# The first batch of a low-rank-adapted layer, split into a base product run during the weight load and a rank-8 correction added later

## The chip, the cores and the metric

The kernel is one program on one core of a Trainium2 chip. The metric is the device time of one execution in microseconds (us), from launch to finish. Before the change the median of three runs is 311.65 us (311.59 to 313.95).

## What is computed

Eight batches of 1024 tokens by 512 features, `x`, and eight condition vectors `cond_1024`. From each condition vector a small network makes two 512 by 8 factors; their product is added to a base matrix, and each batch is multiplied by its own matrix. An FFN with weights and activations rounded to fp8 follows, scaled by the maximum over all tokens.

```python
ae = _layernorm(ada_emb, ln_g, ln_b)
h = gelu(ae @ w1 + b1, approximate=False)
xw = h @ w2 + b2                       # w2: 512 x 8192
x_a, x_b = jnp.split(xw, 2, axis=-1)   # each -> (b, 512, 8)
layer = base_layer[None] + einsum('bdr,bkr->bdk', x_a, x_b)
y = x + einsum('btc,bco->bto', x, layer)
# then: x + (fp8(y * y_scale) @ fp8(weight * w_scale).T * unscale + bias)
```

The maximum of |y| over everything is needed before the FFN can start, so the program has two halves: all layer products, then all FFN products.

## The kernel before, in words

Features lie on the 128 partitions (`KC` = 4 chunks of 128), tokens along the free axis in two halves of `N` = 512. `y` holds all eight batches in SBUF: a batch's tokens are loaded into `y[:, b]` and overwritten by its result. While it is empty, `y` also holds w2: sixteen slices of 1 MB (`w2_slice`, two per product), and w1 and the condition in `y[:, 7]`.

**Load phase.** SyncE's queue (L242 to L275) issues, in order: condition, w1, four small columns, b2, the 16 slices of w2 (four in flight: slice n waits for slice n-4), the first half of batch 0's tokens (after the first w2 product is done with `y[:, 0]`), the base matrix, the second half of batch 0, batch 1 and so on. TensorE computes the condition's hidden vector h (L753, L760), then eight "products" of h with a pair of w2 slices (L781, 8 fp32 matmuls with 32 stationary columns each, two instructions per matmul in the trace), with one matmul for b2 per side (L789), and after each side of four products `finish_factors` (L768) spreads the result to the factor stacks `a_stack` and `b_stack`.

**A batch** (`batch`, on each engine). Full precision is had by splitting: ScalarE rounds to fp32r (`part_hi` L390, `layer_hi` L408), VectorE takes the remainder (`part_lo` L538, `layer_lo` L555), and TensorE does three products, hi*hi, hi*lo and lo*hi (`x_layer`, L835: 48 matmuls of 128x512 per half of the tokens, 96 per batch). The batch's own matrix is made by `layer` (L813, 8 matmuls) and `sum_layer` (L548: plus `base_sb`, to whose diagonal GpSimd has added the identity, L350). ScalarE moves results to `y` (`keep_y`, L400), VectorE takes their maximum (`max_y`, L581) and forms the remainder of the next tokens. Batch 0 is written out, batches 1 to 6 run in a loop of two, batch 7 is written out. Behind batch 0 come the steps for the FFN's weights (maximum L596, scale L599 to L603, scaling by ScalarE L442, rounding by VectorE L653 to L659). Each engine works strictly in the order of its program; semaphores tie them.

`keep_clock` (L799) is eight matmuls whose results are not used, between the first `layer` and the first `x_layer`.

## Time and profile before

| | |
|---|---|
| median of 3 runs | 311.65 us |
| the profiled execution, its own time | 311.75 us |
| its span, first to last instruction | 309.7 us |
| TensorE busy | 280.4 us (91%) |
| VectorE busy | 181.8 us (59%) |
| ScalarE busy | 131.5 us (42%) |
| GpSimd busy | 33.8 us (11%) |
| mean granted TensorE clock | 0.976 |
| chain that ended last | TensorE 78%, DMA 15%, VectorE 2% |

All stretches below are in us from the start of the span. What lies outside the span is 311.75 - 309.7 = 2.05 us. "Granted clock" is the share of TensorE's full clock: 1.00 is 2.4 GHz, 0.50 is 1.2 GHz. The chain is followed back from the last instruction to what released each step.

### The profile page before, as it was taken

To read this page: it belongs to the slowest core of one execution; us is meant where nothing else is said; L and a number is where in the kernel's file an instruction comes from. 1 tells how busy PE (TensorE), PEld (TensorE's weight loads), DVE (VectorE), ACT (ScalarE), POOL (GpSimd) and SP (SyncE) were. 2 spreads that over 40 slices of the span, in tenths; PEclk is the share of its full clock that TensorE was granted. 3 is DMA by queue.
4 is the path that set the end of the run, shared out by engine and by line. 5 is a ranking of instruction groups with operands and counts; after the bars stand their busy time and mean duration, and the time that the engine had idled before them with its cause. 6 is when DMAs were issued, how large, how long until landed. Compare 5 with 4: busy or idle time off the path is not lost.

```text
span 309.7 us, 3357 instructions
## 1 busy us (share of the span) xinstructions
PE 280.4 (91%) x1297; PEld 194.9 (63%) x1303; DVE 181.8 (59%) x172; ACT 131.5 (42%) x116; POOL 33.8 (11%) x40
## 2 busy tenths in 40 slices
PE   0289966999999999999999999999999999999990
PEld 0282311688888888888888888888888544444440
DVE  2100031886796755746747738728733896999662
ACT  3000103434544515525424434433521679766661
POOL 1300000300000000000000000000000037992000
PEclk9999976999999999999999999999999999999996
DMA  6999999999949994000000000000295859999997
GB/s 202 422 424 423 422 415 398 439 423 430 430 129 469 389 288 139 0 0 0 0 0 0 0 0 0 0 0 0 93 364 222 306 144 234 276 260 261 383 421 293
DMA packets 11514, 70.46 MB, mean 227 GB/s; under 512 B 1760, under 2 KB 1760, under 8 KB 7024
## 3 DMA queue, kind: packets, MB, share of 16 engines
q1 hardware_dynamic: 9200, 61.93, 50.8%
q0 software_dynamic: 2304, 8.39, 11.7%
q8 instruction: 7, 0.11, 0.1%
q14 instruction: 3, 0.02, 0.0%
HBM read 53.53 MB, written 25.17 MB: 254 GB/s over the span
## 4 chain that ended last, share of the span: by engine, by line
PE 78%; DMA 15%; DVE 2%; SPq 1%; ACT 1%; issue 1%; DVEq 0%
PE ps L835 56%; PE ps L878 18%; DMA y<-in_w 10%; DMA y<-in_x 4%; PE ps L813 3%; DVE part_lo L538 1%; PE ps L865 1%; ACT part_hi L390 1%; PE ps L799 1%; SPq L246 1%; DVE resid_b L702 0%; ACT y L464 0%; SPq L249 0%; DVE b_stack L527 0%; DVE tile_max L570 0%
## 5 line engine op out<-in xcount | busy, mean ns | idle before, releaser
L835 PE MATMUL ps<-part_hi,layer_hi 128*128 128x512 f32 x256 | 99.8, 390 | 0.0
L835 PE MATMUL ps<-part_lo,layer_hi 128*128 128x512 f32 x256 | 99.7, 389 | 0.0
L835 PE MATMUL ps<-part_hi,layer_lo 128*128 128x512 f32 x256 | 99.6, 389 | 0.0
L581 DVE TENSOR_REDUCE tile_max<-y (+1 forms) x31 | 37.7, 1216 | 47.3 <-ACT y L400 47.3
L878 PE MATMUL ps<-y,w_q 128*128 128x512 bf16 x250 | 57.7, 387 | 0.5
L835 PEld LDWEIGHTS ps<-part_hi,layer_hi 128*128 128x128 f32 x256 | 48.1, 188 | 10.3 <-issue 0.4
L835 PEld LDWEIGHTS ps<-part_hi,layer_lo 128*128 128x128 f32 x256 | 48.1, 188 | 10.1
L835 PEld LDWEIGHTS ps<-part_lo,layer_hi 128*128 128x128 f32 x256 | 48.1, 188 | 9.6
L390 ACT ACTIVATE part_hi<-y 128x2048 fp32r (+1 forms) x16 | 30.6, 1914 | 43.7 <-PE ps L835 31.4
L878 PEld LDWEIGHTS ps<-y,w_q 128*128 128x128 bf16 x256 | 24.2, 96 | 33.7 <-DVE y L691 0.7
L538 DVE TENSOR_TENSOR part_lo<-y,part_hi 128x2048 fp32r<-128x2048 f32 x16 | 36.6, 2287 | 12.2 <-ACT part_hi L390 11.8
L400 ACT ACTIVATE y<-ps 128x1024 f32 (+1 forms) x31 | 31.4, 1014 | 20.2 <-PE ps L835 20.2
L464 ACT ACTIVATE y<-ps,bias_col,sc 128x1024 bf16<-128x1024 f32 (+1 forms) x29 | 33.4, 1181 | 11.9 <-PE ps L878 11.9
L408 ACT ACTIVATE layer_hi<-layer_sum 128x1024 fp32r<-128x1024 f32 x15 | 15.9, 1062 | 50.4 <-PE ps L835 48.5
L555 DVE TENSOR_TENSOR layer_lo<-layer_sum,layer_hi 128x1024 fp32r<-128x1024 f32 x15 | 18.3, 1222 | 14.5 <-ACT layer_hi L408 14.5
L781 PE MATMUL ps<-y,h_spread 128*32 128x512 f32 x128 | 20.6, 792 | 5.6 <-DMA y<-in_w 4.3
L362 POOL DMA_DIRECT2D out<-first_ffn x4 | 5.4, 1347 | 183.7 <-ACT first_ffn L464 183.7
L362 POOL DMA_DIRECT2D out<-y x12 | 20.9, 1873 | 1.9 <-ACT y L464 1.9
L691 DVE TENSOR_SCALAR y<-y 128x2048 int32<-128x2048 int16 (+3 forms) x16 | 19.3, 1227 | 2.8 <-ACT y L453 2.4
L548 DVE TENSOR_TENSOR layer_sum<-ps,base_sb 128x1024 f32<-128x1024 f32 x15 | 17.6, 1215 | 0.0
L781 PEld LDWEIGHTS ps<-y,h_spread 128*32 128x32 f32 x128 | 4.6, 135 | 19.7 <-issue 17.5
L683 DVE TENSOR_SCALAR y<-y,sc 128x2048 f32<-128x2048 f32 (+3 forms) x10 | 13.9, 1386 | 0.0
(83 smaller groups left out, 128.4 us busy)
## 6 DMA issues: line engine op xcount, KB each, us to landing
y<-in_w SPq DMA_DIRECT2D x18, 1024.0 KB, 9.9
y<-in_x SPq DMA_DIRECT2D x7, 2048.0 KB, 9.7
out<-y POOLq DMA_DIRECT2D x12, 512.0 KB, 7.9
resid_a<-in_x SPq DMA_DIRECT2D x4, 1024.0 KB, 6.1
resid_b<-in_x SPq DMA_DIRECT2D x4, 1024.0 KB, 7.7
out<-resid_a SPq DMA_DIRECT2D x8, 512.0 KB, 8.8
out<-resid_b SPq DMA_DIRECT2D x7, 512.0 KB, 6.1
y<-in_x SPq DMA_DIRECT2D x2, 1024.0 KB, 15.3
```

Source lines behind the costliest of these rows:

```text
L362: pool.dma_start(out[t, :, j, :], ffn(t)[:, j, :], accum_op=ALU.add).then_inc(added_by_dma, 16)
L390: act.activation(part_hi[h][:, :, :], y[:, b, :, N * h:N * (h + 1)], ACT.Copy).then_inc(x_hi, 1)
L400: act.activation(y[:, b, 2 * g:2 * g + 2, N * h:N * (h + 1)], ps[:, bank:bank + 2, :], ACT.Copy, scale=KEPT_DOWN).then_inc(y_kept, 1)
L464: act.activation(ffn(t)[:, j, cols], ps[:, 2 * j:2 * j + 2, :].rearrange("p a n -> p (a n)")[:, cols], ACT.Identity, bias=bias_col[:, j:j ...
L538: dve.tensor_tensor(part_lo[h][:, :, :], y[:, b, :, N * h:N * (h + 1)], part_hi[h][:, :, :].bitcast(f32), ALU.subtract).then_inc(x_lo, 1)
L548: dve.tensor_tensor(layer_sum[g][:, :, :], sum_banks(bank), base_sb[:, :, D // 2 * g:D // 2 * (g + 1)], ALU.add).then_inc(layer_summed, 1)
L555: dve.tensor_tensor(layer_lo[:, :, D // 2 * g:D // 2 * (g + 1)], layer_sum[g][:, :, :], layer_hi[:, :, D // 2 * g:D // 2 * (g + 1)].bitcas ...
L581: dve.tensor_reduce(tile_max[:, at:at + 1] if isinstance(b, int) else tile_max[:, bass.ds(at, 1)], src, AX.XY, ALU.max, apply_absolute_val ...
L691: dve.tensor_scalar(at.bitcast(i32), high_half(at), HALF_AND_MORE, TO_STEPS_OF_16, ALU.add, ALU.add)\
L781: last = pe.matmul(ps[QUAD * tile:QUAD * (tile + 1), PRODUCT_BANK + side, :], h_spread[:, chunk, r, :], w2_slice(2 * n + tile % 2)[:, chun ...
L835: last = pe.matmul(ps[:, first_bank + c, :], w_part, x_part[h][:, k, :], start=(k == 0 and w_part is w_hi and x_part is part_hi), stop=(k ...
L878: return pe.matmul(ps[:, 2 * j + h, :], w_q[:, k, P * j:P * (j + 1)], q(t, k, h), start=start, stop=stop)
```

## The change

Batch 0 is taken out of the common scheme.

- SyncE's queue loads the base matrix and the first half of batch 0 ahead of w1, the second half of batch 0 behind the second slice of w2, and the first half of batch 1 ahead of the last two slices of w2; the second half of batch 1 and the FFN's weights follow. Slices of w2 live one batch further up in `y` (`w2_slice`), the last two in `y[:, 2]`. Slice 12 now waits for `spread_ready` (h is done) and `rank_mask_ready`.
- TensorE multiplies batch 0 by base + identity directly (`base_mm`). The first half of the tokens is done in three groups of 12 matmuls around the computation of h, and 12 for the diagonal blocks, before the w2 products; the second half (`second_half`, 12 matmuls per output chunk) is put between the w2 products and the factors.
- The rank-8 part of batch 0 is two thin products: x times the A factor (`turn_across`, 4 matmuls of 256 columns, and `ranks`, 12 matmuls per half), and that times the B factor (`add_lowrank`, 4 matmuls per half). For the second half of the tokens it accumulates on the base product in PSUM; for the first half VectorE adds it to `y` during batch 1.
- h is computed with w1 as the moving operand: 4 matmuls of 32x512 and 4 of 128x8, in place of 16 of 128x8.
- The common scheme starts at batch 1 (`layer(1, 4)`, batches 1 and 2 written out, the loop over 3 to 6). `keep_clock` is gone. VectorE's maxima of batch 0 are taken in batch 2; the scale of the FFN's weights is formed between batches 1 and 2, and their rounding is behind batch 2.

```diff
-            return y[:, n // 2, 2 * (n % 2):2 * (n % 2) + 2, :].rearrange("p a (k n) -> p (a k) n", n=N)
+            home = n // 2 + 1 if n < SLICES - 2 else 2
+            return y[:, home, 2 * (n % 2):2 * (n % 2) + 2, :].rearrange("p a (k n) -> p (a k) n", n=N)
...
             sp.dma_start(cond_sb, cond).then_inc(cond_in, 16)
+            sp.dma_start(base_sb[:, :, :], base).then_inc(base_in, 16)
+            sp.dma_start(y[:, 0, :, 0:N], x[0, :, :, 0:N]).then_inc(x_in[0], 16)
...
-            for n in range(4, SLICES):
-                sp.wait_ge(w2_in[n % 4], 16 * (n // 4))
+            for n in range(SLICES):
+                if n >= 4:
+                    sp.wait_ge(w2_in[n % 4], 16 * (n // 4))
+                if n == SLICES - 4:
+                    sp.wait_ge(spread_ready, 1)
+                    sp.wait_ge(rank_mask_ready, 1)
                 if n == SLICES - 2:
-                    sp.wait_ge(spread_ready, 1)
+                    sp.wait_ge(w2_used, 1)
+                    sp.dma_start(y[:, 1, :, 0:N], x[1, :, :, 0:N]).then_inc(x_in[1], 16)
...
+                    sp.wait_ge(w2_used, 2)
                 sp.dma_start(w2_slice(n), w2_from(n)).then_inc(w2_in[n % 4], 16)
-            sp.wait_ge(w2_used, 1)
-            sp.dma_start(y[:, 0, :, 0:N], x[0, :, :, 0:N]).then_inc(x_in[0], 16)
...
+                    sp.dma_start(y[:, 0, :, N:T], x[0, :, :, N:T]).then_inc(x0_in, 16)
...
             def load_x(b, par, before):
...
+            sp.dma_start(w_stage, w).then_inc(w_in, 16)
             sp.wait_ge(w2_used, PAIRS)
-            sp.dma_start(w_stage, w).then_inc(w_in, 16)
+            sp.wait_ge(ranks_mm, HALVES)
...
                                pattern=[[-1, P]], channel_multiplier=1).then_inc(consts, 1)
+            pool.wait_ge(layer_lo_ready, 2)
+            pool.wait_ge(consts, 4)
+            for k in range(KC):
...
+                act.activation(layer_hi[:, :, cols], base_sb[:, :, cols], ACT.Copy).then_inc(layer_hi_ready, 1)
+            act.wait_ge(x_in[0], 16)
+            act.activation(part_hi[0][:, :, :], y[:, 0, :, 0:N], ACT.Copy).then_inc(x_hi, 1)
+            for k in range(KC):
+                act.wait_ge(base_ready, k + 1)
+                act.activation(layer_hi[:, k, P * k:P * (k + 1)], base_sb[:, k, P * k:P * (k + 1)], ACT.Copy)\
+                    .then_inc(diag_hi_ready, 1)
+            act.wait_ge(h_parts_mm, 1)
+            act.activation(h_parts, ps[:, PARTS_BANK, :], ACT.Copy).then_inc(h_parts_kept, 1)
             for m in range(KC):
                 act.wait_ge(h_sum, KC)
+                act.wait_ge(small_in, 16 * 4)
                 act.activation(h_t[:, m, :], ps_h[:, B * m:B * (m + 1)], ACT.Gelu,
                                bias=b1_col[:, m:m + 1]).then_inc(h_ready, 1)
...
+            for g in range(2):
+                keep_y(0, 0, g, 0)
             keep_product(0)
             act.wait_ge(factor_mm, STACKS)
             act.activation(a_stack[:, :, :], ps[:, FACTOR_BANK[0]:FACTOR_BANK[0] + STACKS, :], ACT.Copy)\
                 .then_inc(stack_hi, 1)
-            split_x(0, 0, 0)
+            act.wait_ge(across_mm, 1)
+            act.activation(across[:, :, :, :].rearrange("p k j n -> p (k j n)"),
+                           ps[:, ACROSS_BANK:ACROSS_BANK + 2, :].rearrange("p a n -> p (a n)"), ACT.Copy)\
+                .then_inc(across_kept, 1)
+            def ranks_high(h):
...
             act.activation(layer_hi[:, :, P:2 * P], layer_sum[0][:, :, P:2 * P], ACT.Copy).then_inc(layer_hi_ready, 1)
-            split_layer(0, 1)
-            batch(0, 0)
+            split_layer(1, 1)
+            act.wait_ge(lowrank_mm, 1)
+            for g in range(2):
+                keep_y(0, 1, g, 0)
+            batch(1, 1)
             act.wait_ge(w_scale_ready, 1)
             act.activation(w_stage, w_stage, ACT.Copy, scale=w_scale).then_inc(w_scaled, 1)
-            with act.Fori(0, (B - 2) // 2) as i:
-                batch(2 * i + 1, 1)
...
+                dve.wait_ge(diag_hi_ready, k + 1)
+                at = slice(P * k, P * (k + 1))
+                dve.tensor_tensor(layer_lo[:, k, at], base_sb[:, k, at], layer_hi[:, k, at].bitcast(f32), ALU.subtract)\
+                    .then_inc(diag_lo_ready, 1)
             dve.wait_ge(h_ready, KC)
             dve.wait_ge(spread_zero, 1)
             for r in range(PER_TILE):
-                last = dve.tensor_copy(h_spread[:, :, r, B * r:B * (r + 1)], h_t[:, :, :])
+                last = dve.tensor_copy(h_spread[:, :, r, B * r:B * (r + 1)], h_t)
             last.then_inc(spread_ready, 1)
             dve.wait_ge(consts, 6)
...
-                    weight_scale()
+                if isinstance(b, int) and b == 1:
+                    add_lowrank()
+                    weight_max()
+                if isinstance(b, int) and b == 2:
+                    dve.wait_ge(lowrank_added, 2)
...
+            split_x(0, 1)
             dve.wait_ge(stack_hi, 1)
             for q in (1, 3):
                 last = stack_low(a_stack, slice(0, STACKS), slice(FACTOR_BANK[0], FACTOR_BANK[0] + STACKS),
                                  QUAD * q, QUAD)
             then(last)
+            dve.wait_ge(rank_mask_ready, 1)
             own_rows(0)
-            split_x(0, 0)
+            dve.wait_ge(across_mm, 1)
...
+                dve.wait_ge(ranks_hi, h + 1)
+                for q in (1, 3):
+                    at = token_ranks[QUAD * q:QUAD * (q + 1), h, :]
+                    last = dve.tensor_tensor(at, ps[QUAD * q:QUAD * (q + 1), RANKS_BANK + h, :], at.bitcast(f32),
+                                             ALU.subtract)
+                last.then_inc(ranks_ready, 1)
+            ranks_low(0)
+            split_x(1, 0)
+            ranks_low(1)
             for s in range(STACKS):
                 dve.wait_ge(stack_hi, 1 + s + 1)
                 stack_low(b_stack, s, FACTOR_BANK[1] + s, 2 * QUAD, 2 * QUAD).then_inc(stack_lo, 1)
-            dve.wait_ge(base_ready, 1)
+            dve.wait_ge(base_ready, KC)
             dve.wait_ge(layer_mm, 1)
...
-            pe.wait_ge(consts, 6)
+            def base_mm(c, k, w_part, x_part, h, start=False, stop=False):
+                return pe.matmul(ps[:, c, :], w_part[:, k, P * c:P * (c + 1)], x_part[h][:, k, :], start=start, stop=stop)
+            OFF_DIAGONAL = [(c, k) for c in range(KC) for k in range(KC) if k != c]
+            pe.wait_ge(layer_hi_ready, 2)
+            pe.wait_ge(x_hi, 1)
+            for c, k in OFF_DIAGONAL:
+                base_mm(c, k, layer_hi, part_hi, 0, start=(k == (c == 0)))
+            pe.wait_ge(consts, 4)
             pe.wait_ge(ae_ready, 1)
             for k in range(KC):
                 pe.matmul(ps_t[:, B * k:B * (k + 1)], ae[:, P * k:P * (k + 1)], ident[0:B, 0:B],
                           start=True, stop=True).then_inc(ae_moved, 1)
+            pe.wait_ge(x_lo, 1)
+            for c, k in OFF_DIAGONAL:
+                base_mm(c, k, layer_hi, part_lo, 0)
             pe.wait_ge(w1_in, 16)
             pe.wait_ge(ae_t_ready, KC)
+            for k in range(KC):
+                last = pe.matmul(ps[QUAD * k:QUAD * (k + 1), PARTS_BANK, :], ae_t[:, k, :], w1_sb[:, k, :],
+                                 start=True, stop=True)
+            last.then_inc(h_parts_mm, 1)
+            pe.wait_ge(layer_lo_ready, 2)
+            for c, k in OFF_DIAGONAL:
+                base_mm(c, k, layer_lo, part_hi, 0)
+            pe.wait_ge(h_parts_kept, 1)
+            pe.wait_ge(h_sel_ready, 1)
             for m in range(KC):
-                for k in range(KC):
-                    last = pe.matmul(ps_h[:, B * m:B * (m + 1)], w1_sb[:, k, P * m:P * (m + 1)], ae_t[:, k, :],
-                                     start=(k == 0), stop=(k == KC - 1))
-                last.then_inc(h_sum, 1)
+                pe.matmul(ps_h[:, B * m:B * (m + 1)], h_parts[:, P * m:P * (m + 1)], h_sel, start=True, stop=True)\
+                    .then_inc(h_sum, 1)
+            pe.wait_ge(diag_lo_ready, KC)
+            for c in range(KC):
+                base_mm(c, c, layer_hi, part_hi, 0)
+                base_mm(c, c, layer_hi, part_lo, 0)
+                last = base_mm(c, c, layer_lo, part_hi, 0, stop=True)
+                if c % 2:
+                    last.then_inc(y_mm, 1)
             def finish_factors(side):
...
+                last.then_inc(ranks_mm, 1)
+            def add_lowrank(h):
+                for c in range(KC):
+                    last = pe.matmul(ps[:, c, :], b_stack[:, 0, P * c:P * (c + 1)], token_ranks[:, h, :],
+                                     start=(h == 0), stop=True)
+                last.then_inc(lowrank_mm, 1)
...
+            for n in range(PER_TILE):
+                product(n)
+            pe.wait_ge(x_lo, 2)
...
+            finish_factors(0)
+            product(4)
+            second_half(1)
+            turn_across()
+            product(5)
+            second_half(2)
...
+            second_half(3, range(2))
+            pe.wait_ge(ranks_ready, HALVES)
...
-                for _ in range(count):
-                    pe.matmul(ps[:, bank, :], stationary, moving, start=True, stop=True)
...
                 if not last:
                     layer(b + 1, 4 * (1 - par))
                 x_layer(b, 1, 4 * (1 - par if last else par), last_tile=last)
-            pe.wait_ge(stack_lo, 1)
-            layer(0, 4)
-            keep_clock(8, 0, b_stack[:, 0, 0:P], b_stack[:, 0, :])
-            pe.wait_ge(stack_lo, STACKS)
-            batch(0, 0)
-            with pe.Fori(0, (B - 2) // 2) as i:
-                batch(2 * i + 1, 1)
-                batch(2 * i + 2, 0)
+            layer(1, 4)
+            pe.wait_ge(ranks_ready, HALVES)
+            add_lowrank(1)
+            def add_lowrank_first():
+                pe.wait_ge(y_kept, 4)
+                add_lowrank(0)
+            batch(1, 1, between=add_lowrank_first)
+            batch(2, 0)
+            with pe.Fori(0, (B - 4) // 2) as i:
+                batch(2 * i + 3, 1)
+                batch(2 * i + 4, 0)
             batch(LAST, LAST % 2, last=True)
```

**TensorE's order up to the first product of the common scheme.** Before (L781 the w2 products, L768 the factors, L813 `layer`, L799 the unused matmuls, L835 the first of batch 0's products):

```order
L753 MATMUL ps<-ident,ae 128x8 x4
L760 MATMUL ps<-ae_t,y 128x8 x16
L781 MATMUL ps<-y,h_spread 32x512 x16
L789 MATMUL ps<-b_sb,spread_b 64x512
L781 MATMUL ps<-y,h_spread 32x512 x24
L768 MATMUL ps<-layer_sum,spread_rows 128x512 x2
L781 MATMUL ps<-y,h_spread 32x512 x8
```

With the change the queue starts with batch 0's products (L881) around the transposes (L894), the two steps of h (L905, L916) and the first w2 products (L944, the b2 matmul L952):

```order
L881 MATMUL ps<-part_hi,layer_hi 128x512 x12
L894 MATMUL ps<-ident,y 128x8 x4
L881 MATMUL ps<-part_lo,layer_hi 128x512 x12
L905 MATMUL ps<-y 32x512 x4
L881 MATMUL ps<-part_hi,layer_lo 128x512 x12
L916 MATMUL ps<-y 128x8 x4
```

Twelve more L881 follow for the diagonal, then the w2 products; 12 more L881 stand behind the fourth, and behind the fifth, sixth and in two parts around the last factors; L983 (`ranks`) stands on both sides of the seventh.

**SyncE's queue.** Before:

```order
L242 DMA y<-in_cond 8x512
L243 DMA y<-in_w 128x2048
...
L249 DMA y<-in_w 128x2048 x4
L256 DMA y<-in_w 128x2048 x12
L259 DMA y<-in_x 128x4x512
L261 DMA base_sb<-in_base 128x2048
L262 DMA y<-in_x 128x4x512
```

With the change (the four small columns and b2, in both cases behind w1, are left out here):

```order
L271 DMA y<-in_cond 8x512
L272 DMA base_sb<-in_base 128x2048
L273 DMA y<-in_x 128x4x512
L274 DMA y<-in_w 128x2048
...
L293 DMA y<-in_w 128x2048 x2
L295 DMA y<-in_x 128x4x512
L293 DMA y<-in_w 128x2048 x12
L290 DMA y<-in_x 128x4x512
L293 DMA y<-in_w 128x2048 x2
```

Four megabytes (base, both halves of batch 0, half of batch 1) now stand ahead of the last slice of w2 that stood behind it.

**VectorE in batch 2** of the changed kernel: the small steps of the weight scale, then the batch, with four maxima of batch 0 ahead of its own two.

```order
L697 TENSOR_SCALAR sc<-w_max 128x1 [waits w_max_ready]
...
L629 TENSOR_SCALAR a_own<-a_stack,rank_mask 128x512
L634 TENSOR_TENSOR part_lo<-y,part_hi 128x2048 [waits x_hi]
L676 TENSOR_REDUCE tile_max<-y 128x1 [waits y_kept,lowrank_added]
L676 TENSOR_REDUCE tile_max<-y 128x1 [waits y_kept] x5
L643 TENSOR_TENSOR layer_sum<-ps,base_sb 128x1024 [waits layer_hi_ready,layer_mm] x2
```

In the loop of the kernel before there are two maxima at that place, and no weight scale ahead of the batch.

## Rows read from the trace of the kernel before

**Rows 1.** The chain that ended last, in order of time: start, us, what.
```profile
5.27 12.20 DMA y<-in_w
...
17.48 9.92 DMA y<-in_w
...
27.42 9.92 DMA y<-in_w
...
37.73 13.42 DMA y<-in_x
...
51.18 1.92 ACT part_hi L390
...
53.12 2.29 DVE part_lo L538
...
56.19 1.22 PE ps L813 x8
57.41 1.84 PE ps L799 x8
...
59.27 11.16 PE ps L835 x48
70.43 0.95 PE ps L813 x8
71.38 21.79 PE ps L835 x96
```

**Rows 2.** SyncE, the base matrix (L261): its issue, and issue to landing.
```profile
L261 SPq DMA_DIRECT2D base_sb<-in_base x1: 607/607/607, 38.4 to 38.4; - x1
...
DMA to landing us min/median/max: 15.2/15.2/15.2
```

**Rows 3.** SyncE's w1 DMA (L243), same view.
```profile
L243 SPq DMA_DIRECT2D y<-in_w x1: 370/370/370, 1.3 to 1.3; - x1
...
DMA to landing us min/median/max: 4.8/4.8/4.8
```

**Rows 4.** Timeline of TensorE in the load phase: start, us, what, [idle before].
```profile
12.35 1.87 PE L753 MATMUL ps<-ident,ae 8*128 8x8 f32 x8 [12.35 <-POOL bands L332]
15.35 6.97 PE L760 MATMUL ps<-ae_t,y 128*128 128x8 f32 x32 [1.13 <-DVE ae_t L506]
23.63 5.99 PE L781 MATMUL ps<-y,h_spread 128*32 128x512 f32 x32 [1.31 <-DVE h_spread L512]
29.55 1.07 PE L789 MATMUL ps<-b_sb,spread_b 8*64 8x512 f32 x2
30.55 5.36 PE L781 MATMUL ps<-y,h_spread 128*32 128x512 f32 x48
35.83 1.98 PE L768 MATMUL ps<-layer_sum,spread_rows 128*128 128x512 f32 x4
...
43.60 3.64 PE L781 MATMUL ps<-y,h_spread 128*32 128x512 f32 x16 [2.93 <-DMA y<-in_w]
48.60 3.64 PE L781 MATMUL ps<-y,h_spread 128*32 128x512 f32 x16 [1.35 <-DMA y<-in_w]
```

**Rows 5.** Busy time by stretch: us, busy (instructions) per engine, granted clock, DMA share, GB/s.
```profile
24.00:25.00 1.00, 1.00 (x8) 0.20 (x4) 0.00 (x0) 0.00 (x0) 0.00 (x0) 1.00 1.02 426
...
28.00:29.00 1.00, 1.00 (x12) 0.22 (x8) 0.00 (x0) 0.00 (x0) 0.00 (x0) 1.00 0.98 410
...
42.00:43.00 1.00, 0.00 (x0) 0.00 (x0) 0.00 (x0) 0.00 (x0) 0.00 (x0) 0.53 0.95 401
...
51.00:52.00 1.00, 1.00 (x8) 0.00 (x0) 0.00 (x0) 0.82 (x1) 0.00 (x0) 0.50 0.90 365
```

**Rows 6.** Timeline of VectorE: a weight-scale step, maximum, two sums, splits.
```profile
69.22 0.15 DVE L601 TENSOR_SCALAR sc<-sc 128x1 f32<-128x1 f32 x1
...
84.62 1.21 DVE L581 TENSOR_REDUCE tile_max<-y 128x1 f32<-128x1024 f32 x1
...
97.51 2.35 DVE L548 TENSOR_TENSOR layer_sum<-ps,base_sb 128x1024 f32<-128x1024 f32 x2
99.78 2.28 DVE L538 TENSOR_TENSOR part_lo<-y,part_hi 128x2048 fp32r<-128x2048 f32 x1
101.98 1.22 DVE L555 TENSOR_TENSOR layer_lo<-layer_sum,layer_hi 128x1024 fp32r<-128x1024 f32 x1
```

**Rows 7.** Timeline of ScalarE: matrix rounding, a move, the FFN weights' scaling.
```profile
60.89 1.06 ACT L408 ACTIVATE layer_hi<-layer_sum 128x1024 fp32r<-128x1024 f32 x1 [1.90 <-DVE layer_sum L548]
...
83.35 1.01 ACT L400 ACTIVATE y<-ps 128x1024 f32<-128x1024 f32 x1
84.25 2.00 ACT L442 ACTIVATE y<-y,sc 128x2048 f32<-128x2048 f32 x1
```

More of the change, by code:

```diff
@@ new lines, in ranks @@
+            def ranks(h):
+                pe.wait_ge(across_kept, 1)
+                for k in range(KC):
+                    for j, x_part in ((0, part_hi), (0, part_lo), (1, part_hi)):
+                        last = pe.matmul(ps[:, RANKS_BANK + h, :], across[:, k, j, :], x_part[h][:, k, :],
+                                         start=(k == 0 and j == 0 and x_part is part_hi), stop=(k == KC - 1 and j == 1))
+                last.then_inc(ranks_mm, 1)
[4 more added lines that the diff above has]
+                last.then_inc(lowrank_mm, 1)
```

219 lines of the change are left out of this document (151 added, 68 removed).

## The prediction

> **What bounds the kernel now.** I read the chain of waits first. From 59.27 us on it is TensorE's alone: half a batch of 48 products takes 11.16, then per batch 0.95 for its own matrix and 21.79 for 96 products, without a gap between them [rows 1]. So from there an edit pays only if it takes TensorE's work away. Up to 37.7 the chain is DMA, slices of w2, four megabytes per 9.92, so 2.48 us per MB [rows 1]; then the first half of batch 0's tokens (landed at 37.73 + 13.42 = 51.15), ScalarE's rounding (1.92), VectorE's remainder (2.29), and the factors and first matrix, before product 1 of 96 at 59.27 [rows 1]. The timeline of TensorE shows what it does meanwhile: each w2 product takes 1.79 (48 instructions in 5.36) where it runs at full pace, and it waits 2.93 and 1.35 for slices [rows 4]. TensorE has room under the load, and 22.7 us of work (a batch) that stands behind it. The change puts one batch into that room. The common scheme's batch 1 starts at 71.38 + 21.79/2 = 82.27 before; I work out where it starts now.
>
> **The load, with four megabytes more ahead of the last slice.** Numbering megabytes in the order of the queue, before: the 5th lands at 17.48, the 9th at 27.42, the 13th at 37.34 [rows 1], the 18th (batch 0's half) at 51.15 and the 19th, the base matrix, at 38.45 + 15.2 = 53.65 [rows 2]. The last slice was the 17th and is now the 21st: two more at 2.5 give 58.7. By 2.48 from the 13th on it would be 57.2, by (51.15 - 37.34)/5 = 2.76 it is 59.4. I take 58.7. The eighth slice (last of the fourth product) was the 9th and is now the 12th: 37.34 - 2.48 = 34.9.
>
> **TensorE up to the fourth product.** The first DMA took 4.8 us to land, issued at 1.26 [rows 3], so the base is there at 6.1, batch 0's half 2.5 later, rounded by ScalarE (1.92) at 10.5. There TensorE starts. The clock: the row from 24.00 shows 8 instructions per us, that from 28.00 has 12 [rows 5]; the first 32 took 5.99 where 32 at full pace take 3.6 [rows 4]. The granted clock reads 1.00 in both [rows 5], yet the first of them has the pace of the row at 51.00, granted 0.50, so I read 24.00 as the lower level, 1.2 GHz. A 128x512 product is 11.16/48 = 0.23, so 12 are 2.75, and 4.6 to 5.5 for the first 12, which start from rest. Then the transposes 1.87, 12 products 2.75, the first step of h 0.9 (as half a w2 product), 12 products 2.75, the second step 8 x 0.22 = 1.75 (15.35: 32 in 6.97), the diagonal 2.75 [rows 4]. Sum 17.4, until 27.9. h's way through ScalarE and VectorE took 23.63 - 22.32 = 1.3 before [rows 4] and lies under the diagonal's 2.75, so costs nothing; without that cover it would cost the 1.3. Three products (5.4) and b2's matmul (1.0, from 29.55 to 30.55) end at 34.3, and the fourth product waits for its slice at 34.9. Up to here DMA decides, and an error in the sum of up to 0.6 costs nothing.
>
> **TensorE from 34.9 on.** Five products at 1.79: 8.95. b2: 1.0. Second half of batch 0, 4 x 12 products: 11.0. `ranks`, 2 x 12: 5.5. `finish_factors` twice at 1.92 (35.83 to the next group; the row says 1.98 with its tail): 3.84. `turn_across`, 4 of 256 columns: 0.5 (0.95 for 8, [rows 1]). Sum 30.8, until 65.7. The eighth product stands 24.3 into this list (four products, b2, three chunks, both `ranks`, one `finish_factors`, `turn_across`), at 59.2, against slices at 58.7: DMA and TensorE end together, and 59.4 would add 0.2. ScalarE's and VectorE's steps (a rounding 1.92, a remainder 2.3, moves of 1.0) stand between products that do not need them at once; the tightest is the rounding of the second `ranks` and its remainder, about 1.8 us, which the last `finish_factors` waits for and which the eighth product (1.79) and half a chunk (1.4) cover.
>
> **The handover to the common scheme.** From the first `layer` to the first of the 96 it took 59.27 - 56.19 = 3.08, a chain through VectorE and ScalarE that the unused matmuls only covered [rows 1]. Now it covers `add_lowrank` for one half (4 products, 0.9, hidden). Batch 1 starts at 65.7 + 3.1 = 68.8. Gain against 82.27: 13.4.
>
> **What is added behind.** The other half's `add_lowrank`: 4 x 0.23 = 0.9 in TensorE's queue, all on the path. It waits for ScalarE to have emptied the banks: the same chain put its matrix rounding at 60.89 to 61.95, 2.7 behind the batch's start, and two moves of 1.0 make 4.7 [rows 7]; TensorE arrives at 24 x 0.23 = 5.5: hidden. ScalarE's next rounding (6.6), VectorE's remainder (8.9) and its addition of that half (two passes as the sums' 2.35, [rows 6]) end at 11.3, and TensorE needs the banks at 5.5 + 0.9 + 5.5 = 11.9: hidden, by 0.6. Where that cover is gone it costs what is late, up to 1.
>
> Batch 2 is the tight one for VectorE and ScalarE. Counted from its start: maximum of batch 1 done at 85.83 - 82.27 = 3.6, weight scale three small steps (0.55) 4.1, ScalarE's scaling of the weights 2.0 [rows 7] and rounding 1.92: 8.0, VectorE's remainder 2.28: 10.2, six maxima at 1.15 spacing: 17.1, two sums: 19.4, remainder: 21.6, matrix remainder 1.22: 22.8 [rows 6]. TensorE comes to batch 3 at 22.74. So 0 to 0.7 of wait; I take 0.3. Before, the scaling lay between batches 0 and 1 with two maxima, not six. Handovers in the cut-up queue, about a dozen whose data are just ready: 0.2.
>
> Sum: -13.4 + 0.9 + 0.3 + 0.2 = -12.0. The profiled execution 311.75 - 12.0 = **299.8 us** (span 297.7). Its time is 0.10 over the median of 311.65, so nothing is corrected for that. The FFN half is untouched; its later DMAs (copies of x) had ended long before their use, and now start when the FFN weights are ready, some 40 us before it.
>
> **Rivals.**
>
> *The clock falls while TensorE waits on slices, or never rises.* Before, after TensorE stopped at 40.67 the granted clock was 0.53 in the row from 42.00 and still 0.50 at 51.00, with two products in between at 3.64 instead of 1.79 [rows 4, 5]. So cut-up work did not bring it back for ten microseconds. Now the waits are 0.6 and near 0, and between the products stand 12 full-width ones. If a fall like that one comes behind 34.9, some ten microseconds at half pace cost 5: 304.8. It ends on the other side of "before" where more than 12.0 us of work that would be done at full pace runs at half, that is 24 us of low clock: all of 30.8 at half pace is +30.8, 330.5. For it: the long first stretch of small work. Against: no gap as long as 2.93. Ten microseconds: 10 in 100; more than 24: 4 in 100.
>
> The Trainium skill (TensorE: Matmul & The Clock Gate, section HAM oscillation) says that matmul groups shorter than the DMA wait between them run at the low clock every time; the rows at 43.60 and 48.60 agree (3.64 each), and by it this load phase stays fast only as long as its waits are short.
>
> *The load is the bound.* If the four megabytes come at 2.76 from the 5th on, the last slice lands at 17.48 + 16 x 2.76 = 61.6, 2.6 behind TensorE: 302.4. For it: the slowest stretch before, with other loads beside. Against: 2.48 in the 20 us ahead of it [rows 1]. 9 in 100.
>
> *The queue stops at slice 12,* which now waits for h. It must be issued by about 37.4 (when the 9th slice landed plus one place); h is ready near 26.5. Its margin is ten microseconds; each one beyond is lost fully. 2 in 100, at 302 to 312.
>
> *VectorE is late in batches 1 to 3* by more than I count: each of its steps is about 1.2, so one step late is 301. 11 in 100; it lies in the range.
>
> **How the numbers follow.** The forecast's own mechanism with its small lateness (298.2 to 301.5) has 64 in 100: the low end is 0.5 less for the products at 1.76, 0.5 for no wait at batch 3 and handovers, 0.5 less in the handover chain. The load and part of the clock case widen it: range 298.0 to 304.5, leaving out under 2 in 10. A measurement of this kernel tells about 1% from no change, 3.1 us. Faster by over 1% (below 308.5): 0.93. Within 1%: 0.02. Slower: 0.05, from the clock and the queue.
>
> **What would show it.** Batch 1's first product near 68.8 in the chain; the fourth w2 product waiting for DMA at 34.9 and the eighth starting at 59.2; granted clock 1.00 from 28 on; a wait of under 0.7 at the start of batch 3; 22.7 per batch after. Wrong would be: a low clock between 30 and 66, TensorE waiting for a ScalarE or VectorE step in the load phase by more than a microsecond in total, or batches longer than 22.8.

## The result, and the profile after

| | before | changed |
|---|---|---|
| median | 311.76 us (311.59 to 313.95, 4 runs) | 300.94 us (300.62 to 302.10, 4 runs) |
| span of the profiled execution | 309.7 us | 298.6 us |
| mean granted clock | 0.976 | 0.992 |
| TensorE busy | 280.4 us (91%) | 276.7 us (93%) |
| VectorE busy | 181.8 us (59%) | 185.2 us (62%) |
| ScalarE busy | 131.5 us (42%) | 135.3 us (45%) |

The ratio is 0.9642, with a 95% interval of 0.9606 to 0.9677: 3.6% faster. Forecast were 299.8, with a range of 298.0 to 304.5. Measured again on a chip beside the variants below, it was 300.66 us and 0.9625 (0.9592 to 0.9659).

TensorE's busy time has hardly fallen (3.7 us), though the gain is 11: the 96 products of batch 0 are still done, but under the load.

The chain of waits of the changed kernel (start, us, what), which answers to [rows 1]:

```profile
8.82 16.76 DMA y<-in_w
...
25.61 9.93 DMA y<-in_w
...
35.67 1.92 PE ps L944 x16
37.59 2.95 PE ps L881 x12
40.55 1.72 PE ps L931 x4
42.26 1.85 PE ps L944 x16
...
53.34 2.79 PE ps L983 x12
...
60.98 1.85 PE ps L944 x16
62.84 1.58 PE ps L881 x6
64.42 1.72 PE ps L931 x4
66.14 1.38 PE ps L881 x6
67.52 0.50 PE ps L1032 x4
...
70.34 5.72 PE ps L1056 x24
76.06 0.94 PE ps L990 x4
77.00 5.46 PE ps L1056 x24
...
106.15 22.00 PE ps L1056 x96
...
129.11 21.79 PE ps L1056 x96
```

DMA is in the load phase's chain up to 35.5 only, and ends with the slice for the fourth w2 product. From 35.67 to the end of the layer products every step is TensorE's, but for the chain through VectorE and ScalarE from 68.0 to 70.3. Batch 1 starts at 70.34, against 82.27 before. Its first half contains `add_lowrank` (0.94) between its two parts, and batch 3 starts late once: 22.00 in place of 21.79.

TensorE's timeline in the load phase (start, us, what, [idle before]), against [rows 4]:

```profile
11.10 4.43 PE L881 MATMUL ps<-part_hi,layer_hi 128*128 128x512 f32 x12 [11.10 <-ACT part_hi L413]
15.46 1.05 PE L894 MATMUL ps<-ident,y 8*128 8x8 f32 x8
23.25 0.95 PE L916 MATMUL ps<-y 128*128 128x8 f32 x8
35.67 1.92 PE L944 MATMUL ps<-y,h_spread 128*32 128x512 f32 x16 [2.18 <-DMA y<-in_w]
```

The first group of 12 products takes 4.43. The same eight transposing instructions that took 1.87 before take 1.05 behind it, and the 128x8 matmuls of h take 0.12 each, not 0.22. I read this as the clock: before, this small work ran at the low level, although its rows read 1.00, and now the full-width products ahead of it have brought the clock up (the run with early matmuls below tries that for the first group). One wait for a slice is left, 2.18 us, and the granted clock stays up through it:

```profile
34.00:36.00 2.00, 0.33 (x4) 0.19 (x8) 0.00 (x0) 0.00 (x0) 0.00 (x0) 1.00 1.00 418
```

The columns are: stretch, its length, busy time (instructions) of TensorE, its weight loads, VectorE, ScalarE and GpSimd, granted clock, DMA share, GB/s.

### The profile page after: what moved, and what is told of

Its sections match the earlier page's. It is cut to its first block, busy times and chain, and to the rows that moved or that the text cites. A ratio compares the mean times of both kernels' runs of the same rounds, so it can differ in the third digit from the quotient of the medians.

```text
span 298.6 us, 3321 instructions
## 1 busy us (share of the span) xinstructions
PE 276.7 (93%) x1301; PEld 192.0 (64%) x1307; DVE 185.2 (62%) x182; ACT 135.3 (45%) x124; POOL 34.6 (12%) x41
## 4 chain that ended last, share of the span: by engine, by line
PE 84%; DMA 9%; SPq 2%; DVE 1%; issue 1%; ACT 1%; DVEq 0%
PE ps L1056 51%; PE ps L1104 19%; DMA y<-in_w 9%; PE ps L881 4%; PE ps L944 3%; PE ps L1032 2%; PE ps L983 2%; PE ps L931 1%; SPq L293 1%; PE ps L1091 1%; SPq L277 1%; ACT y L539 0%; DVEq L52 0%; PE ps L952 0%; PE ps L990 0%
## 5 line engine op out<-in xcount | busy, mean ns | idle before, releaser
L1056 PE MATMUL ps<-part_lo,layer_hi 128*128 128x512 f32 x224 | 87.2, 389 | 0.0
L1056 PE MATMUL ps<-part_hi,layer_lo 128*128 128x512 f32 x224 | 87.2, 389 | 0.0
L1056 PEld LDWEIGHTS ps<-part_hi,layer_lo 128*128 128x128 f32 x224 | 42.1, 188 | 8.9
L1056 PEld LDWEIGHTS ps<-part_lo,layer_hi 128*128 128x128 f32 x224 | 42.1, 188 | 8.4
L443 ACT ACTIVATE part_hi<-y 128x2048 fp32r (+1 forms) x15 | 28.7, 1915 | 24.8 <-PE ps L1056 24.8
L634 DVE TENSOR_TENSOR part_lo<-y,part_hi 128x2048 fp32r<-128x2048 f32 x15 | 34.3, 2289 | 7.6 <-ACT part_hi L443 7.3
L460 ACT ACTIVATE layer_hi<-layer_sum 128x1024 fp32r<-128x1024 f32 x13 | 13.8, 1062 | 44.1 <-PE ps L1056 37.8
L881 PE MATMUL ps<-part_hi,layer_hi 128*128 128x512 f32 x32 | 13.2, 476 | 11.1 <-ACT part_hi L413 11.1
L650 DVE TENSOR_TENSOR layer_lo<-layer_sum,layer_hi 128x1024 fp32r<-128x1024 f32 x13 | 15.9, 1223 | 11.3 <-ACT layer_hi L460 11.3
L881 PEld LDWEIGHTS ps<-part_hi,layer_hi 128*128 128x128 f32 x32 | 7.0, 222 | 16.0 <-issue 14.6
L944 PE MATMUL ps<-y,h_spread 128*32 128x512 f32 x128 | 15.2, 597 | 2.2 <-DMA y<-in_w 2.2
L643 DVE TENSOR_TENSOR layer_sum<-ps,base_sb 128x1024 f32<-128x1024 f32 x13 | 15.3, 1216 | 0.0
```

The lines of the kernel that those rows point to most:

```text
L443: act.activation(part_hi[h][:, :, :], y[:, b, :, N * h:N * (h + 1)], ACT.Copy).then_inc(x_hi, 1)
L634: dve.tensor_tensor(part_lo[h][:, :, :], y[:, b, :, N * h:N * (h + 1)], part_hi[h][:, :, :].bitcast(f32), ALU.subtract).then_inc(x_lo, 1)
L650: dve.tensor_tensor(layer_lo[:, :, D // 2 * g:D // 2 * (g + 1)], layer_sum[g][:, :, :], layer_hi[:, :, D // 2 * g:D // 2 * (g + 1)].bitcas ...
L881: return pe.matmul(ps[:, c, :], w_part[:, k, P * c:P * (c + 1)], x_part[h][:, k, :], start=start, stop=stop)
L944: last = pe.matmul(ps[QUAD * tile:QUAD * (tile + 1), PRODUCT_BANK + side, :], h_spread[:, chunk, r, :], w2_slice(2 * n + tile % 2)[:, chun ...
L1056: last = pe.matmul(ps[:, first_bank + c, :], w_part, x_part[h][:, k, :], start=(k == 0 and w_part is w_hi and x_part is part_hi), stop=(k ...
```

## The experiments

The main theory: the load sets the pace up to the fourth w2 product, TensorE's own work from there to the factors, and the gain is a batch of work hidden under the load, less what the longer load costs. The rivals: the load sets the pace further on; TensorE's work sets it everywhere; the order of the load itself is part of the gain; the unused matmuls that fell away were needed.

**Eight unused matmuls ahead of the fourth w2 product.**

```diff
-            for n in range(PER_TILE):
+            for n in range(PER_TILE - 1):
                 product(n)
+            for _ in range(8):
+                pe.matmul(ps[:, 5, :], layer_hi[:, 0, 0:P], part_hi[0][:, 0, :], start=True, stop=True)
+            product(PER_TILE - 1)
```

> Eight unused 128x512 matmuls (8 x 0.23 = 1.84 us at full pace) stand ahead of the fourth w2 product, where TensorE waits 2.18 us for a slice of w2. My theory (the load decides up to the fourth product): they fit into the wait, so the fourth product still starts near 35.7 and the time stays at 300.9, within 0.4. Rival (TensorE's own work decides over the whole load phase, the wait is made up later by nothing): +1.8, 302.8.

**The same eight just behind it.**

```diff
             for n in range(PER_TILE):
                 product(n)
+            for _ in range(8):
+                pe.matmul(ps[:, 5, :], layer_hi[:, 0, 0:P], part_hi[0][:, 0, :], start=True, stop=True)
```

> The same eight unused matmuls stand just behind the fourth w2 product. My theory (from the fourth product on TensorE's own work decides, not the slices still to come): all of the 1.84 us shows, batch 1 starts near 72.2 and the time is 302.8. Rival (TensorE has room ahead of a later slice, which decides in truth): they are hidden there, and the time rises by less than 0.5, to 301.4 at most.

TensorE's timeline around them, first with the eight ahead (L998), then behind:

```profile
33.64 2.11 PE L998 MATMUL ps<-part_hi,layer_hi 128*128 128x512 f32 x8
36.26 1.92 PE L944 MATMUL ps<-y,h_spread 128*32 128x512 f32 x16 [0.51 <-DMA y<-in_w]
```
```profile
35.62 1.92 PE L944 MATMUL ps<-y,h_spread 128*32 128x512 f32 x16 [2.32 <-DMA y<-in_w]
37.47 2.11 PE L998 MATMUL ps<-part_hi,layer_hi 128*128 128x512 f32 x8
```

Ahead, the wait shrinks from 2.18 to 0.51 and the product still waits for its slice, which came 0.6 later in that execution (36.26). Batch 1 starts at 70.96, later by that 0.6 and by nothing of the matmuls. Behind, they show in full: batch 1 at 72.09, 1.75 later. The medians are 301.32 (ratio 0.9636) and 302.72 (0.9667), 1.4 us apart on the same chip. So the same work costs nothing on one side of the fourth product and its whole length on the other. TensorE's work as the bound everywhere is refuted, and so is room behind the fourth product.

**Most of `ranks` left out:** one of 12 matmuls per half is kept, so batch 0's rank-8 part is not computed in full.

```diff
-                for k in range(KC):
-                    for j, x_part in ((0, part_hi), (0, part_lo), (1, part_hi)):
-                        last = pe.matmul(ps[:, RANKS_BANK + h, :], across[:, k, j, :], x_part[h][:, k, :],
-                                         start=(k == 0 and j == 0 and x_part is part_hi), stop=(k == KC - 1 and j == 1))
+                last = pe.matmul(ps[:, RANKS_BANK + h, :], across[:, 0, 0, :], part_hi[h][:, 0, :], start=True, stop=True)
```

> Of x times the A factor only one of 12 matmuls per half is left, so batch 0's rank-8 part is not what the reference asks: 22 matmuls, about 5.3 us of TensorE's work (2.79 and 3.00 for twelve), are left out between the sixth and the eighth w2 product. If only TensorE's work decided, the time would fall by 5.3 to 295.6. With the last slice landing at 58.5 to 58.8 the eighth product, which TensorE would reach at 55.7, must wait for it: the gain is 2.2 to 2.5, time 298.6. This is the floor that the load sets for the changed kernel.

TensorE at the eighth w2 product, and the busy time behind it:

```profile
58.60 3.11 PE L944 MATMUL ps<-y,h_spread 128*32 128x512 f32 x16 [3.43 <-DMA y<-in_w]
```
```profile
59.00:60.00 1.00, 1.00 (x12) 0.43 (x8) 0.24 (x1) 0.00 (x0) 0.00 (x0) 0.60 1.09 434
60.00:61.00 1.00, 1.00 (x9) 0.00 (x0) 0.00 (x0) 0.00 (x0) 0.00 (x0) 0.50 1.02 424
```

The last slice lands at 58.6. In the changed kernel it is issued at 46.1 and lands 12.7 later, at 58.8, and TensorE comes to it at 60.98. So the load's floor lies 2.2 to 2.4 below. But of the 2.4 here only 0.7 reached batch 1 (69.67): behind the wait of 3.43 the clock was down at 0.50, the eighth product took 3.11 in place of 1.92, and the half chunk behind it 2.03 in place of 1.58. The median is 299.87 (0.9585, interval 0.9544 to 0.9626), where 298.6 were expected. I had counted the wait and not the clock behind it.

**The first chunk of the second half moved into the wait.**

```diff
-            for n in range(PER_TILE):
+            for n in range(PER_TILE - 1):
                 product(n)
             pe.wait_ge(x_lo, 2)
             second_half(0)
+            product(PER_TILE - 1)
             finish_factors(0)
```

> The first chunk of batch 0's second half (12 products, 2.95 us) moves from behind the fourth w2 product to ahead of it, into the wait of 2.18. If the load decides only there, the fourth product starts at 33.5 + 2.95 = 36.5 (0.8 later), the rest follows 2.2 us earlier, the eighth product comes to about 58.8, where its slices land at 58.5 to 58.8, and the time falls by 2.2 to 298.7. Rival (the load decides at the eighth product as well, its last slice a little later than seen): the gain is cut to 1 or less. Rival (the wait is elsewhere in truth, in ScalarE's or VectorE's steps for batch 0): no gain.

The wait for the slice is gone, another takes its place:

```profile
39.51 1.98 PE L931 MATMUL ps<-layer_sum,spread_rows 128*128 128x512 f32 x4 [0.72 <-ACT layer_sum L433]
```

The chunk had covered ScalarE's move of the product. Batch 1 starts at 69.56, 0.8 ahead, where 2.2 were expected: 0.7 went into this wait, the factors took 1.98 behind it and not 1.72, and the fourth product started at 36.87, 0.4 later than expected, since the first group of products took 5.1 in that execution, not 4.4. The median is 300.52 (0.9606, interval 0.9582 to 0.9630), where 298.7 were expected.

**The load's order alone, in the kernel before.** The base matrix and both halves of batch 0 ahead of the last slices; batch 0 computed as before. To make room the slices lie one batch further up and wait as in the changed kernel, except for the rank mask. Half of batch 1, the fourth megabyte, stays behind.

```diff
-            return y[:, n // 2, 2 * (n % 2):2 * (n % 2) + 2, :].rearrange("p a (k n) -> p (a k) n", n=N)
+            home = n // 2 + 1 if n < SLICES - 2 else 2
+            return y[:, home, 2 * (n % 2):2 * (n % 2) + 2, :].rearrange("p a (k n) -> p (a k) n", n=N)
...
+            sp.dma_start(base_sb[:, :, :], base).then_inc(base_in, 16)
+            sp.dma_start(y[:, 0, :, 0:N], x[0, :, :, 0:N]).then_inc(x_in[0], 16)
             sp.dma_start(w1_sb, w1).then_inc(w1_in, 16)
...
+                if n == 1:
+                    sp.dma_start(y[:, 0, :, N:T], x[0, :, :, N:T]).then_inc(x0_in, 16)
...
+                if n == SLICES - 4:
+                    sp.wait_ge(spread_ready, 1)
                 if n == SLICES - 2:
-
-                    sp.wait_ge(spread_ready, 1)
+                    sp.wait_ge(w2_used, 2)
...
-            sp.dma_start(y[:, 0, :, 0:N], x[0, :, :, 0:N]).then_inc(x_in[0], 16)
-
-            sp.dma_start(base_sb[:, :, :], base).then_inc(base_in, 16)
-            sp.dma_start(y[:, 0, :, N:T], x[0, :, :, N:T]).then_inc(x0_in, 16)
```

> The kernel before, with only the order of the load changed: base matrix and both halves of batch 0 (3 MB) ahead of the last slices of w2, as in the changed kernel, but with all of batch 0's products still behind the factors. My theory (the changed kernel pays for the longer load and gains by the hidden products): the last slice lands some 7.7 us later than 48.4, near 56.2, the wait for batch 0's tokens behind it is gone, and batch 0 starts near 66.4 instead of 59.27: +7, 319 to 320. Rival (the load's order itself is part of the gain, the products hidden under it are worth only the rest): no more than +2.

TensorE's fourth and last w2 products there, and its chain's first step of batch 0:

```profile
35.37 3.05 PE L782 MATMUL ps<-y,h_spread 128*32 128x512 f32 x16 [2.33 <-DMA y<-in_w]
...
56.25 3.45 PE L782 MATMUL ps<-y,h_spread 128*32 128x512 f32 x16 [3.04 <-DMA y<-in_w]
```
```profile
66.01 11.13 PE ps L836 x48
```

The median is 318.04, the ratio 1.016 (1.0108 to 1.0212): +5.9, where 319 to 320 were expected. In the profiled execution (318.77, the slowest of the four) batch 0 starts 6.7 later than before (66.01 against 59.27, forecast +7). About 1.5 of that is the last product, at the low clock (3.45 against 1.92). The order of the load is a price, not part of the gain. With it batch 1 would start at 66.01 + 23.0 = 89.0; in the changed kernel it is 70.34. So, by the traces, what the change does beside the order (hiding batch 0 above all) is worth 18.7 us, and 6.7 of them are paid back for the load: 12.0, less 1.4 behind batch 1's start. The split is a rough one: the order tried here moves three of the four megabytes.

**Half of batch 1 behind the last slices.**

```diff
                 if n == SLICES - 2:
 
-                    sp.wait_ge(w2_used, 1)
-                    sp.dma_start(y[:, 1, :, 0:N], x[1, :, :, 0:N]).then_inc(x_in[1], 16)
-
                     sp.wait_ge(w2_used, 2)
...
+            sp.dma_start(y[:, 1, :, 0:N], x[1, :, :, 0:N]).then_inc(x_in[1], 16)
             sp.dma_start(y[:, 1, :, N:T], x[1, :, :, N:T]).then_inc(x1_in, 16)
```

> The changed kernel with the first half of batch 1 loaded behind the last pair of w2 slices instead of ahead of it. The last slice lands 2.5 us earlier (near 56.2), but TensorE comes to it at 60.98 only; ScalarE's rounding of batch 1's half ends near 60.9 and VectorE's remainder near 63.2, the second half's ranks then at 64.6, just where the last factors want them (64.4). My theory: no change, within 0.5 of 300.9. Rival (loading it ahead is worth what it says): +1 or more. Other rival (the load was the limit at the end): -1 or more.

```profile
64.68 1.98 PE L929 MATMUL ps<-layer_sum,spread_rows 128*128 128x512 f32 x4 [0.68 <-DVE token_ranks L750]
```

The wait is the one that I had put at 0.2 (64.6 against 64.4): VectorE's remainder of batch 1's tokens is in front of the last ranks, and the factors wait 0.68 for them. Batch 1 starts at 70.86, 0.5 later, though the fourth product had its slice 0.4 sooner (35.25): from there it takes 35.6, against 34.7 in the changed kernel (70.34 - 35.67). The wait is 0.68 of that, and the factors take 1.98 behind it in place of 1.72. The median is 301.5 (0.9664). The half batch ahead of the last slices is worth 0.9 in the trace, more than the 0.5 that I allowed for, and less than the medians can tell.

**Unused matmuls ahead of the first tokens.** `warm` is a view of `part_lo[1]`, filled with ones.

```diff
+            pe.wait_ge(warm_there, 1)
+            for _ in range(34):
+                pe.matmul(ps[:, PARTS_BANK, :], warm[:, 0:P], warm[:, P:P + N], start=True, stop=True)
             pe.wait_ge(layer_hi_ready, 2)
             pe.wait_ge(x_hi, 1)
```

> The changed kernel with 34 unused bf16 matmuls of 128x512 from the start of the program on, in the time in which TensorE waits for the first tokens (11.1 us). My reading of the first group (12 products in 4.43, where later ones take 3.0): the clock is at 1.2 GHz there although the row says 1.00. Then the first group now takes 3.0 and all up to the fourth product is 1.4 us earlier, which goes into the wait there (2.18 becomes 3.6): no gain. In the run that left out most of the ranks a wait of 3.43 made the clock fall; if it falls here too, the fourth product and what follows cost 1 to 1.5 us more: 300.9 to 302.4. Rival (the first group is slow for another reason): it still takes 4.4 us, time 300.9.

```profile
10.95 3.01 PE L884 MATMUL ps<-part_hi,layer_hi 128*128 128x512 f32 x12
...
14.78 1.05 PE L900 MATMUL ps<-ident,y 8*128 8x8 f32 x8 [0.82 <-POOL ident L363]
...
31.99 3.20 PE L950 MATMUL ps<-y,h_spread 128*32 128x512 f32 x16 [1.04 <-DMA y<-in_w]
...
36.96 1.92 PE L950 MATMUL ps<-y,h_spread 128*32 128x512 f32 x16 [1.76 <-DMA y<-in_w]
```
```profile
33.00:34.00 1.00, 1.00 (x8) 0.27 (x4) 0.00 (x0) 0.00 (x0) 0.00 (x0) 0.50 1.00 418
```

The first group takes 3.01 in place of 4.43 behind the unused matmuls. That is what a clock that starts at the low level gives; another cause was not tried. I read from it that a granted clock of 1.00 in the rows ahead of the first recorded change doesn't show the low level. The Trainium skill (TensorE: Matmul & The Clock Gate, Part 1) gives 1.2 GHz as the level that TensorE starts from; these two rows agree.

The time got worse all the same, 302.8 (0.9694). The gain went into waits, as expected; in one of them the clock fell (0.50 at 33), and the slice for the fourth product landed at 36.96. Of the 1.3 by which batch 1 starts later (71.62), that slice accounts for all. Whether the matmuls had a part in its lateness is not shown.

**The wait filled, and the maxima of batch 0 divided** between batch 2 and the place behind the weights' rounding.

```diff
-            for n in range(PER_TILE):
+            for n in range(PER_TILE - 1):
                 product(n)
-
             pe.wait_ge(x_lo, 2)
             second_half(0)
+            product(PER_TILE - 1)
+            second_half(1, range(2))
             finish_factors(0)
             product(4)
-            second_half(1)
+            second_half(1, range(2, KC))
...
-                    for h in range(2):
-                        for g in range(2):
-                            max_y(0, h, g)
+                    for g in range(2):
+                        max_y(0, 0, g)
...
+            for g in range(2):
+                max_y(0, 1, g)
```

> As the kernel that moved the first chunk of batch 0's second half ahead of the fourth w2 product, and half of the second chunk (6 products, 1.5 us) between the fourth product and the first factors, where that kernel waited 0.72 for ScalarE; two of batch 0's four maxima move from batch 2 to behind the rounding of the weights. Expected: batch 1 starts at 69.56 - 0.72 = 68.8 (70.34 in the changed kernel), and batch 3 starts without the 0.2 of wait: 1.5 + 0.2 faster than the changed kernel, 299.2. Rival (the eighth product, now near 59.4, meets its slices at 58.5 to 59.2, late in some runs): gain of 1.0.

```profile
46.64 0.74 PE L973 MATMUL ps<-ident_r,a_own 128*128 128x256 f32 x4 [0.69 <-DVE a_own L629]
```
```profile
105.97 21.79 PE ps L1058 x96
...
128.73 22.07 PE ps L1058 x96
```

No wait for a slice is left, but batch 1 starts at 70.18, only 0.2 ahead. The work between the factors and the turning of A had shrunk, and TensorE waits 0.69 there for VectorE; the first group took 4.99. The maxima show the same pattern: batch 3 now starts in time (21.79 where it was 22.00), and batch 4 is late by 0.28 instead. The median is 300.93 (0.9625), no gain.

**That wait removed as well,** with and without the 34 matmuls at the start, beside the changed kernel on the same chip; the maxima are as in the changed kernel again. VectorE fills their operand here, not GpSimd, whose select of `ident` TensorE had waited for (0.82 above).

```diff
             second_half(1, range(2, KC))
-            turn_across()
             product(5)
+            turn_across()
```

> The changed kernel as it stands, beside the two variants below on the same chip. Expected from its first measurement: batch 1's first product between 69.9 and 71.0 (fourth w2 product between 35.0 and 36.3, the spread that the runs so far showed for its slice), ratio to the kernel before 0.964, batch 3's start 0.2 late.

> As the kernel that filled TensorE's wait ahead of the fourth product with a chunk of batch 0 and put half a chunk ahead of the first factors, and in addition the turning of the A factor now stands behind the sixth w2 product, so that the 0.69 of wait for VectorE's batch-0 rows goes too; the maxima stay as in the changed kernel. If what was left of the gain was lost in that wait and in the later start, TensorE has no wait from the first tokens to the last factors, and batch 1 starts near 69.4, 0.9 ahead of the changed kernel: ratio 0.961. Rival (the eighth product meets its slices, landing at 58.5 to 59.5): 0.3 to 0.5.

> The same with 34 unused matmuls ahead of the first tokens, which brought the first group from 4.43 to 3.01. With the wait filled, the 1.4 to 2.0 can now show: TensorE comes to the fourth product at 35.4 and to the eighth near 58.9, close to their slices (35.0 to 36.3, 58.5 to 59.2), so about 1.0 is left of it: batch 1 at 68.4, ratio 0.958. Rival (the short waits for slices bring the clock down, as at 33 us in the run with these matmuls alone): no gain over the kernel without them, or a loss of 1.

| same chip | median, us | ratio (95% interval) | batch 1 starts | slice waits behind 28 us |
|---|---|---|---|---|
| changed kernel | 300.66 | 0.9625 (0.9592 to 0.9659) | 70.53 | 0.88 |
| filled | 300.32 | 0.9621 (0.9587 to 0.9655) | 69.70 | 0.88 |
| filled, early matmuls | 300.32 | 0.9623 (0.9588 to 0.9657) | 69.49 | 0.63, 1.27 |

Where the waits lie, without the early matmuls and with them:

```profile
46.38 1.92 PE L944 MATMUL ps<-y,h_spread 128*32 128x512 f32 x16 [0.88 <-DMA y<-in_w]
```
```profile
31.25 1.92 PE L950 MATMUL ps<-y,h_spread 128*32 128x512 f32 x16 [0.63 <-DMA y<-in_w]
46.16 1.92 PE L950 MATMUL ps<-y,h_spread 128*32 128x512 f32 x16 [1.27 <-DMA y<-in_w]
```

TensorE now waits at the sixth product, whose slices land at 46.2 to 46.4; the changed kernel comes to it at 47.5. So all that a filled wait can gain is 1.2, and 0.8 to 1.0 of it is had in the trace. In the medians it is 0.3, inside the intervals. Expected were 69.4 and 68.4 for batch 1: the wait at the sixth product was not foreseen. Nothing here beats the changed kernel by more than can be measured.

**The kernel before without its eight unused matmuls.**

```diff
-            keep_clock(8, 0, b_stack[:, 0, 0:P], b_stack[:, 0, :])
```

> The kernel before without the eight unused matmuls between the first layer product and the first of the 96, which the change also drops. My reading: they only fill a wait of about 1.9 us for VectorE and ScalarE; the granted clock is 1.00 from 53 us on. Without them batch 0 still starts at 59.3 and the time is unchanged, 311.8 within 0.5. Rival (they keep the clock up through that wait): batch 0's first products at half pace, up to +3.

```profile
59.31 0.47 PE L835 MATMUL ps<-part_hi,layer_hi 128*128 128x512 f32 x1 [1.86 <-DVE layer_lo L645]
```
```profile
58.00:59.00 1.00, 0.00 (x0) 0.00 (x0) 0.90 (x2) 1.00 (x2) 0.00 (x0) 1.00 1.04 442
59.00:60.00 1.00, 0.69 (x3) 0.63 (x4) 1.00 (x3) 0.04 (x1) 0.00 (x0) 1.00 0.86 361
```

The profiled execution bears my reading out: batch 0 starts at 59.31 after a wait of 1.86, at clock 1.00, and took 311.33 us. The 12 executions together do not: median 314.07, up to 315.87, ratio 1.006 (1.0032 to 1.0089). Without the matmuls the kernel is slower by 0.3 to 0.9%. That the clock falls in that wait in some executions would explain it. The timed executions point that way: the mean granted clock is 0.978 on average over the 12, against 0.983 over the 17 of the kernel before. An estimate from these: a mean clock lower by 0.005 over 311 us is 3.1 us more at half the clock, which costs 1.6 us if all of it is on the path, and the mean times differ by 1.6 (313.8 against 312.1). Where in the execution the clock falls no profile shows; it stays open.

## Why the prediction was right or wrong

**What bounds the kernel, and the sum's sign:** right. The chain begins with slices of w2 and is TensorE's afterwards; the two padded kernels place the border at the fourth product, as forecast. Predicted was -12.0, measured is -11.1 in span and -10.8 in the medians.

**The load.** The slice for the fourth product was put at 34.9. The product that waited for it started at 35.67, and between 34.99 and 36.96 in the other runs where it waited. The miss is in the assumption that one row of the kernel before holds to 0.1. Most of it was there early: the eighth megabyte landed at 25.58 (8.82 + 16.76), where the rows of before give 27.42 - 2.48 = 24.94, and the four behind it took 9.93, as before. Why the first eight were later is not known. The last slice was put at 58.7; it landed at 58.8.

**TensorE up to the fourth product:** the sum of 17.4 was too high, since it took 16.0 (11.10 to 27.07, where the diagonal ends). I took the transposes and the second step of h from rows at the low clock (1.87 and 0.22 each); behind full-width products they run at the full one (1.05 and 0.12). TensorE waited 2.2 for the slice, not 0.6. The error cost nothing because it lay on the side of more room.

**TensorE from 34.9 on: the step that failed,** by size. The list was put at 30.8 and took 31.85 (35.67 to 67.52). Chunks of 12 products took 2.95 where they stand behind a w2 product, not 2.75; half of batch 0 in one row [rows 1] has no change of shape in it. The same chunk behind the eight unused full-width matmuls took 2.72:

```profile
39.58 2.72 PE ps L881 x12
```

The two `ranks` took 5.79, not 5.5: 2.79 behind a chunk, 3.00 behind a w2 product. The w2 products took 1.85, not 1.79, and the first of the list 1.92. `finish_factors` at 1.72 gave 0.4 back. Each change from a w2 product to full-width ones cost about 0.2, and I had taken the durations from long runs of one kind. So the eighth product came at 60.98, 2.2 behind its slice, where the prediction had the two half a microsecond apart.

**The handover** took 2.82 (67.52 to 70.34), against 3.08. Batch 1 therefore starts at 70.34, not 68.8: 0.8 from the slice, 1.05 from the list, less 0.26.

**Behind it.** `add_lowrank` cost 0.94 (0.9 forecast) and waited for nobody. Batch 3's wait was 0.21 (0.3), and the divided maxima confirm that VectorE's row of maxima made it. Not in the sum was 0.26 in batch 1's first half (5.72 for 24 products, 5.46 for the second 24): the start of the common scheme costs this once, before in batch 0 (11.16 for 48) and now in batch 1. I compared a batch from the middle with one at the start. The 0.2 for handovers was not there as such. The last store landed 0.6 sooner in the profiled execution; the rest is -11.93 + 0.94 + 0.26 + 0.21 = -10.5. The 0.6 was in no term of the sum: that the span comes within 0.9 of the forecast is luck by that much.

**The rivals.** The clock stayed at 1.00 in every row of the load phase in the changed kernel; its fall is real, though, and came in variants, behind 1.04 in the kernel with early matmuls and behind 3.43 in the one with short ranks. The Trainium skill (TensorE: Matmul & The Clock Gate, HAM oscillation) describes matmul groups that are shorter than the DMA wait between them as running at the low clock every time. The changed kernel has no such groups: over 22 us of unbroken work (from 11.10 on) stand ahead of its 2.18, and the clock did not fall. In the kernel with short ranks 20 us of unbroken work (34.99 to 55.17) stand ahead of the 3.43, and it fell all the same, so that condition is not what decided there. The two rows that the prediction sets beside the rule ran at the low clock, but the wait between them (1.35) is shorter than the group (3.64), so they are no clear case of it. The load as the bound at the end did not come about; its price was summed too high by 0.2, as 61.6 - 59.2 is 2.4, not 2.6. Slice 12's wait for h did not stop the queue: the slice was issued at 38.0, and h had been ready since before 27.0, where the first w2 product starts.

## What to carry to other kernels

Work that can start early is worth moving under a load even if its operands lengthen that load: here, by the traces, 6.7 us of longer load bought some 18.7 us of hidden work. Count such a piece of work by rows in which it stands between other kinds of work, not by the middle of a long run, and count the first group of a stage apart from the later ones. When a wait is filled, look for what the moved work used to cover: three times here the wait came back at the next engine or the next transfer, and eight unused matmuls on either side of a suspected wait show cheaply where it ends.

## What the runs showed of the hardware that I had not expected

- The row's clock of 1.00 at the start of a program does not show the low level: groups of 12 products took 4.43 to 5.46 there, and 3.01 and 3.10 behind early matmuls.
- The length of a wait alone did not decide whether the clock fell: it stayed up behind 2.18 and 2.32 us of waiting, and fell behind 1.04, 2.33 and 3.43 (the 2.33 in the kernel before with the changed load order, where the fourth product took 3.05 and the next row reads 0.51). What decides was not tried.
- The same slice of w2 landed up to 2 us apart in executions of kernels with the same order of loads (34.99 to 36.96 us).
- A full-width chunk of 12 products took 2.95 us behind a w2 product (32 stationary columns) and 2.72 behind full-width matmuls.
- Leaving out the unused matmuls in a wait of 1.86 us went with 0.6% more time in the timed executions of the kernel before, while the profiled one showed nothing of it.
